# Token-major expert sums, a row-wise second norm and chunked q, k, v between two expert layers

**Trace summary.** One profiled execution on the slowest core, in us unless ns is written; L12 is line 12 of the kernel. 1 busy time (PEld: TensorE's weight loads), 2 busy tenths in 40 slices (PEclk: granted clock), 3 DMA queues, 4 the chain that ended last, 5 costly groups with the idle time before them and its releaser, 6 DMA issues. The chain is left out here.

```text
span 404.6 us, 7906 instructions
## 1 busy us (share of the span) xinstructions
PE 331.8 (82%) x2380; PEld 286.7 (71%) x2380; DVE 220.4 (54%) x593; ACT 210.1 (52%) x550; POOL 178.6 (44%) x202
## 2 busy tenths in 40 slices
PE   2889999999795589999999365989726999999904
PEld 0349999998563378999999142577624999999802
DVE  3536555641377726677776168177684244455416
ACT  4663233334366556776665123557653577766413
POOL 4827852530003277667775200000305777777720
PEclk9999999999998669999999957999966699999955
DMA  7634544522381348821111530000031122111156
GB/s 231 255 61 101 101 90 94 78 39 35 67 382 54 112 145 286 334 64 54 52 48 41 154 75 1 0 0 2 0 104 31 56 54 54 55 54 50 50 151 188
DMA packets 34184, 38.47 MB, mean 95 GB/s; under 512 B 3680, under 2 KB 28640, under 8 KB 33376
## 3 DMA queue, kind: packets, MB, share of 16 engines
q1 hardware_dynamic: 22620, 25.79, 21.7%
q0 software_dynamic: 4096, 8.40, 6.8%
q10 hardware_dynamic: 7428, 3.77, 4.3%
HBM read 24.31 MB, written 7.34 MB: 78 GB/s over the span
## 5 line engine op out<-in xcount | busy, mean ns | idle before, releaser
L1353 PE MATMUL bank<-x_cols,w_block 128*128 x688 | 97.9, 288 | 4.0 <-ACT x_cols L681 3.5
L1353 PEld LDWEIGHTS bank<-x_cols,w_block 128*128 128x128 f32 x688 | 89.0, 202 | 6.6 <-issue 6.3
L509 POOL DMA_INDIRECT x_rows<-tok,token x64 | 60.8, 950 | 51.0 <-DVE dest L960 29.4
L516 POOL DMA_INDIRECT y<-wide,dest x64 | 62.4, 975 | 23.1 <-issue 13.4
L1370 PE MATMUL bank<-w_down,h_cols 128*128 x500 | 69.9, 276 | 1.3 <-DVE wide L1025 1.3
L1370 PEld LDWEIGHTS bank<-w_down,h_cols 128*128 128x128 f32 x500 | 62.5, 192 | 1.9 <-issue 1.7
L1263 PE MATMUL bank<-cmap,cw 128*128 128x112 f32 (+2 forms) x480 | 57.3, 274 | 1.6 <-DMA cmap<-heads 1.6
L1263 PEld LDWEIGHTS bank<-cmap,cw 128*128 128x128 f32 x480 | 55.7, 192 | 3.4 <-DMA cmap<-heads 2.5
L678 ACT ACTIVATE w_block<-w_up 128x512 f32 x86 | 53.5, 622 | 1.1 <-issue 0.8
L321 POOL TENSOR_TENSOR cw<-taps 128x640 f32<-128x640 f32 x24 | 35.8, 1514 | 36.7 <-PE bank L1263 30.6
L503 POOL MEMSET wide<- 128x4096 f32 x2 | 7.0, 3512 | 97.1 <-DVE xs L1106 60.7
(11 more groups left out here) (195 smaller groups left out, 517.4 us busy)
## 6 DMA issues: line engine op xcount, KB each, us to landing
w_up<-in_up_dram SPq DMA_DIRECT2D x4, 1024.0 KB
cmap<-heads SPq DMA_DIRECT2D x48, 64.0 KB
w_up<-in_w_dram SPq DMA_DIRECT2D x1, 2048.0 KB, 7.8
w_down<-in_w_dram SPq DMA_DIRECT2D x1, 2048.0 KB, 13.4
tok<-ln_sq SPq DMA_DIRECT2D x8, 256.0 KB, 2.4
w_down<-in_down_dram SPq DMA_DIRECT2D x4, 512.0 KB
wide<-y SPq DMA_DIRECT2D x8, 256.0 KB, 5.4
ln_sq<-y ACTq DMA_DIRECT2D x8, 256.0 KB, 6.1
```

What stands on the lines that cost most here:

```text
L509: pool.indirect_dma_start(out=x_rows[:, j % RING, :], out_offset=None, in_=tok_dram[r], in_offset=bass.IndirectOffsetOnAxis(ap=token[r][:, ...
L516: pool.indirect_dma_start(out=y_dram[r], in_=y_acc[:, s * C:(s + 1) * C], in_offset=None, out_offset=bass.IndirectOffsetOnAxis(ap=dest[r][ ...
L1353: mm = pe.matmul(bank[2 + j % UPS][:, i * 128:(i + 1) * 128], w_block[:, j % 3, i * 128:(i + 1) * 128], x_cols[:, bass.ds(place[j] & ((NB ...
```

**Old kernel.**

| | us |
|---|---|
| median of three runs | 408.9 (406.47 to 410.2) |
| profiled execution, its own time | 406.32 |
| span of the profiled execution | 404.6 |
| PE (TensorE) busy | 331.8 (82%) |
| DVE (VectorE) busy | 220.4 (54%) |
| ACT (ScalarE) busy | 210.1 (52%) |
| POOL (GpSimd) busy | 178.6 (44%) |

**Reference program.**

```python
x = x + _L0_conv_ref(_ln_c(x), ...)          # linear attention with depthwise convolution
t = _to_tokens(x)
t = t + _L0_ffn_ref(_ln_t(t), ...)           # 8 experts, 2 per token, GELU
x = _from_tokens(t, x)
x = x + _L1_conv_ref(_ln_c(x), ...)          # softmax attention, below
t = _to_tokens(x)
t = t + _L1_ffn_ref(_ln_t(t), ...)           # 16 experts, 2 per token, gated SiLU
x = _from_tokens(t, x)

def _L1_conv_ref(x, wq, bq, wk, bk, wv, bv, wo, bo):
    q, k, v = (_conv1x1(x, w, b).reshape(b_, c, n) for w, b in ((wq, bq), (wk, bk), (wv, bv)))
    scores = jnp.einsum('bcn,bcm->bnm', q, k) / jnp.sqrt(c)
    attn = jax.nn.softmax(scores, axis=-1)
    out = jnp.einsum('bcm,bnm->bcn', v, attn)
    return _conv1x1(out, wo, bo)

def _ln_c(v, eps=1e-06):                     # over the channels of each position
    m, s = jnp.mean(v, axis=1, keepdims=True), jnp.var(v, axis=1, keepdims=True)
    return (v - m) / jnp.sqrt(s + eps)
```

**Modification.** Sums of the experts stay with tokens on the partitions. TensorE turns the residual to rows in PSUM right behind the expert layer's last products, VectorE adds the second weighted row to it, ScalarE weighs the first, and their join makes the new residual: on GpSimd in the first layer, on VectorE in the last. The second norm takes its statistics and its scaling on these rows (GpSimd multiplies by the inverse deviation), and TensorE turns the normalised rows to channels, one chunk at a time; each chunk's queries, keys and values follow at once. In the attention loop two products with the identity put the residual into the PSUM tile that the product with the values is added to, and VectorE's last step only adds the bias. The output is stored token-major, and the host's reshaping follows. TensorE's keep-clock products stand behind the residual's turning.

```diff
                         out_offset=bass.IndirectOffsetOnAxis(ap=dest[r][:, s:s + 1], axis=0))\
                         .then_inc(m.scattered, 16)
+            def join(c):
+                pool.wait_ge(y_weighed, 4 * c + 4)
+                pool.wait_ge(y_added, 4 * c + 4)
+                pool.tensor_tensor(chunk(xs, c), chunk(xc, c), chunk(ln_sq, c), ALU.add).then_inc(x_moe, 1)
+            def normalise(c):
+                inv = ln_r[:, 1, 4 * c:4 * c + 4]
+                pool.wait_ge(ln_inv, c + 1)
+                pool.tensor_tensor(chunk(xc, c).rearrange("p (t c) -> p t c", c=C),
+                                   chunk(xs, c).rearrange("p (t c) -> p t c", c=C),
+                                   inv.unsqueeze(2).broadcast_to([128, 4, C]), ALU.mult).then_inc(ln_norm, 1)
             moe_pool(0, E0)
+            for c in range(NCH + 1):
+                if c < NCH:
+                    join(c)
+                if c >= 1:
+                    normalise(c - 1)
             moe_pool(1, E1)
...
                             act.activation(h_in[:, j % HBUF, 0:F1], bank[2 + j % UPS][:, 0:F1], ACT.Silu)\
                                 .then_inc(m.act, 1)
-            def weigh_first(r, behind=None):
-                y_load(act, r, 1)
-                act.wait_ge(rt_weights, r + 1)
-                for i in range(TT):
+            def weigh_first(r, c):
+                for i in range(4 * c, 4 * c + 4):
                     if i % 4 == 0:
-                        act.wait_ge(y_in[i // 4], 32 * (r + 1))
+                        act.wait_ge(y_in[c], 32 * (r + 1))
                     act.activation(xc[:, i * 128:(i + 1) * 128], xc[:, i * 128:(i + 1) * 128], ACT.Copy,
                                    scale=pair_w[:, 0, i:i + 1]).then_inc(y_weighed, 1)
-                    if behind and i % 4 == 3 and i > 3:
-                        behind(i // 4 - 1)
+            def norm_columns(c):
+                act.wait_ge(ln_turned, c + 1)
+                act.activation(chunk(xn, c), bank[4 + c % 2][:, :], ACT.Copy).then_inc(ln_out, 1)
+            def query_key_copy(c):
+                for j, (dst, b) in enumerate(((sq_q, "bq"), (sq_k, "bk"))):
+                    act.wait_ge(sq_qk_mm, 2 * c + j + 1)
+                    act.activation(chunk(dst, c), bank[6 + j][:, :], ACT.Identity, bias=vec(b)).then_inc(sq_qk_out, 1)
             token_scales(0)
             token_rows(0)
             router_exp(0)
             moe_act(0, E0, NI0)
             load_table(ACT.Sqrt)
-            weigh_first(0, ln_root_of)
-            ln_root_of(NCH - 1)
+            y_load(act, 0, 1)
+            act.wait_ge(rt_weights, 1)
+            weigh_first(0, 0)
+            weigh_first(0, 1)
+            ln_root_of(0)
+            weigh_first(0, 2)
+            weigh_first(0, 3)
+            norm_columns(0)
+            ln_root_of(1)
+            query_key_copy(0)
+            ln_root_of(2)
+            norm_columns(1)
+            query_key_copy(1)
+            ln_root_of(3)
             load_table(ACT.Exp)
-            for c in range(NCH):
-                for j, (dst, b) in enumerate(((sq_q, "bq"), (sq_k, "bk"))):
-                    act.wait_ge(sq_qk_mm, 2 * c + j + 1)
-                    act.activation(chunk(dst, c), bank[4 * j + c % 2][:, :], ACT.Identity,
-                                   bias=vec(b)).then_inc(sq_qk_out, 1)
+            for c in (2, 3):
+                norm_columns(c)
+                query_key_copy(c)
             for i in range(B + 2):
                 if i < B:
                     st = sq_st[:, i % 3, :, :]
...
             token_rows(1)
             router_exp(1)
             moe_act(1, E1, NI1)
-            weigh_first(1)
+            y_load(act, 1, 1)
+            act.wait_ge(rt_weights, 2)
+            for c in range(NCH):
+                weigh_first(1, c)
         @block.vector
...
             def moe_sum(r, c):
+                dve.wait_ge(y_in[c], 32 * (r + 1))
+                dve.wait_ge(y_turned, NCH * r + c + 1)
                 for i in range(4 * c, 4 * c + 4):
                     rows = slice(i * 128, (i + 1) * 128)
-                    dve.wait_ge(y_weighed, TT * r + i + 1)
-                    dve.scalar_tensor_tensor(out=xc[:, rows], in0=ln_sq[:, rows], scalar=pair_w[:, 1, i:i + 1],
-                                             in1=xc[:, rows], op0=ALU.mult, op1=ALU.add).then_inc(y_added, 1)
-            def moe_add(r, c):
-                dve.wait_ge(y_turned, NCH * r + c + 1)
-                dve.tensor_tensor(chunk(xs, c), chunk(xs, c), bank[c][:, :], ALU.add).then_inc(x_moe, 1)
+                    dve.scalar_tensor_tensor(out=ln_sq[:, rows], in0=ln_sq[:, rows], scalar=pair_w[:, 1, i:i + 1],
+                                             in1=bank[c][:, (i % 4) * 128:(i % 4 + 1) * 128],
+                                             op0=ALU.mult, op1=ALU.add).then_inc(y_added, 1)
+            def join_last(c):
+                dve.wait_ge(y_weighed, TT + 4 * c + 4)
+                dve.wait_ge(y_added, TT + 4 * c + 4)
+                dve.tensor_tensor(chunk(xs, c), chunk(xc, c), chunk(ln_sq, c), ALU.add).then_inc(x_moe, 1)
             def ln_stats_of(c):
-                dve.wait_ge(ln_turned, c + 1)
+                dve.wait_ge(x_moe, c + 1)
                 for i in range(4 * c, 4 * c + 4):
-                    dve.bn_stats(x_stat[:, i, :], bank[c][:, (i % 4) * 128:(i % 4 + 1) * 128]).then_inc(ln_stats, 1)
+                    dve.bn_stats(x_stat[:, i, :], xs[:, i * 128:(i + 1) * 128]).then_inc(ln_stats, 1)
                 for i in range(4 * c, 4 * c + 4):
                     dve.wait_ge(ln_stats, i + 1)
                     dve.bn_aggr(x_mv[:, i, :], x_stat[:, i, :]).then_inc(ln_aggr, 1)
-            def ln_diagonals(c):
-                inv = ln_r[:, 1, 4 * c:4 * c + 4]
+            def ln_inverse(c):
                 dve.wait_ge(ln_root, c + 1)
-                dve.reciprocal(inv, ln_r[:, 0, 4 * c:4 * c + 4]).then_inc(ln_inv, 1)
-                dve.wait_ge(ln_inv, 2 * c + 1)
-                if c >= 2:
-                    dve.wait_ge(ln_spread, c - 1)
-                dve.tensor_tensor(ln_diag[:, c % 2, :, :], ident[:, :].unsqueeze(1).broadcast_to([128, 4, 128]),
-                                  inv.unsqueeze(2).broadcast_to([128, 4, 128]), ALU.mult).then_inc(ln_inv, 1)
-            def ln_scale(c):
-                dve.wait_ge(ln_spread, c + 1)
-                dve.tensor_tensor(chunk(xn, c), chunk(xs, c), bank[4 + c][:, :], ALU.mult).then_inc(ln_out, 1)
+                dve.reciprocal(ln_r[:, 1, 4 * c:4 * c + 4], ln_r[:, 0, 4 * c:4 * c + 4]).then_inc(ln_inv, 1)
+            def value_rows(c):
+                dve.wait_ge(sq_v_mm, c + 1)
+                dve.tensor_copy(sq_vT[:, 4 * c:4 * c + 4, :],
+                                bank[c][:, :].rearrange("p (j q) -> p j q", j=4)).then_inc(sq_v_out, 1)
             router(0, E0)
             moe_vector(0, E0, NI0, w_up0)
             dve.wait_ge(rt_weights, 1)
-            for c in range(NCH + 3):
+            for c in range(NCH + 2):
                 if c < NCH:
                     moe_sum(0, c)
                 if 1 <= c <= NCH:
-                    moe_add(0, c - 1)
+                    ln_stats_of(c - 1)
                 if c >= 3:
-                    ln_scale(c - 3)
-                if 2 <= c < NCH + 2:
-                    ln_diagonals(c - 2)
+                    value_rows(c - 3)
                 if 1 <= c <= NCH:
-                    ln_stats_of(c - 1)
-            for g in range(4):
-                dve.wait_ge(sq_v_mm, g + 1)
-                dve.tensor_copy(sq_vT[:, 4 * g:4 * g + 4, :],
-                                bank[V_BANKS[g]][:, :].rearrange("p (j q) -> p j q", j=4)).then_inc(sq_v_out, 1)
+                    ln_inverse(c - 1)
             for i in range(B + 3):
                 if i < B:
                     dve.wait_ge(sq_s, i + 1)
                     dve.tensor_reduce(sq_st[:, i % 3, 0, :], bank[i % 3][:, :].rearrange("p (j m) -> p j m", j=2),
                                       AX.X, ALU.max).then_inc(sq_max, 1)
+                if i == 0:
+                    value_rows(3)
                 if 1 <= i <= B:
                     k = i - 1
                     st = sq_st[:, k % 3, :, :]
...
                     k = i - 3
                     image = xs[:, k * S:(k + 1) * S]
                     dve.wait_ge(sq_mm, k + 1)
-                    dve.scalar_tensor_tensor(out=image, in0=bank[4 + k % 2][:, 0:S], scalar=bvo[:, :], in1=image,
-                                             op0=ALU.add, op1=ALU.add).then_inc(x3_ready, 1)
+                    dve.tensor_scalar(image, bank[4 + k % 2][:, 0:S], bvo[:, :], None, ALU.add).then_inc(x3_ready, 1)
             router(1, E1)
             moe_vector(1, E1, NI1, w_up1)
...
                 if c < NCH:
                     moe_sum(1, c)
                 if c >= 1:
-                    moe_add(1, c - 1)
+                    join_last(c - 1)
         @block.tensor
...
```

(95 more changed lines are left out.)

**Predicted.** Between the expert stages a chain of dependent steps, not one engine, was taken as the bound. Chain -5.5, attention +2.5 and end -0.7 gave -3.7 us, so 405.0, shaded to 404.8 us; range 400.5 to 409.0.

**Effect.** The edit saved 2.8% of the run time.

The kernel after the change takes 397.36 us (median of ten runs, 396.17 to 398.83), the kernel before it 409.23 us (ten runs, 406.10 to 411.66). The ratio is 0.9723, with a 95% interval from 0.9688 to 0.9758: faster by 2.8%, or 11.9 us between the medians. The profiled execution after took 396.65 us, with a span of 394.9 us; before it was 406.32 us, near the fast end of the ten runs, and 404.6 us.

The account below looks back on a forecast made before the run.

Parts of the forecast that it names:

- the term for this stretch: First expert rows' landing to first row maximum: maximum starts near 260 us, 5 us saved, 7 if the clock rises sooner.
- the front: Start of the second norm, after the first expert rows' landing: first turned chunk ready near 239 us.
- GpSimd's passes: Second norm: two added GpSimd passes for each chunk, estimated at 1.2 us for 128x512.
- The clock as the whole reason: Expert rows' landing to first row maximum: time is saved because TensorE's clock rises sooner; forecast 7 us instead of 5.
- Attention's price: Attention loop: two identity products add 0.4 us of TensorE per image, 2.5 us over eight images.
- The end: Kernel's end: no transpose or PSUM pass behind the last chunk's sum, so the last addition comes about 0.7 us earlier.
- The rival forecast: Norm stage: queue order makes products wait, half clock lasts, about 411 us; slower by over 1% given 0.12.

**Why the prediction was wrong.**

**What saved the time.** Queries, keys and values now run beside a shorter norm, and each of the two saves about half. From the landing of the expert rows to the first row maximum the kernel took 34.49 us before and 23.69 us after the change, 10.80 us less, in the two executions profiled first; two more executions of the kernel before took 36.25 and 37.53 us. In one profiled execution each, the shorter norm alone, with q, k and v behind its last chunk, took 29.77 us there (402.39 us in all, against 409.53), and q, k and v by chunk alone, on the old norm, took 30.39 us (403.04 us in all). Against 36.09 us, the mean of the three executions before, that is 6.3 us for the shorter norm, 5.7 us for the chunks and 12.4 us for both. The two alone add up to 12.0 us, so it is not shown that they gain or lose by being together: executions of one kernel differ by more. With the products behind the norm, the last chunk is ready 14.9 us behind the landing and 14.9 us of products and copies follow; with the products between its links it is ready 20.8 us behind the landing (251.48 us), and 2.9 us follow.

**The step that failed** is the term for this stretch. The forecast said that half clock would last until about 250 us and that the first maximum would start near 260 us; it put the saving at 5 us, 7 if the clock rose sooner, and entered 5.5 us in its sum. The maximum started at 254.41 us, and 10.80 us were saved against the very execution that the rows came from. The mechanism and the direction were right and the size was half of the truth; even the 7 us were too little. Two parts of the working were off. Half clock ended before 242 us: the pair of query and key products took 3.71 us once and 1.98 us each of the other three times, where half clock until 250 us would also have slowed the pairs that started at 243.34 and 248.28 us. And the front came sooner: the first turned chunk was ready at 237.49 us (the turn at 236.37 took 1.12 us), not near 239. How the 5.3 us that were missed divide between the two was not tried. The likely reason for the earlier clock is the products that now come chunk by chunk and kept TensorE busy from 238.17 us on: with them behind the norm, half clock lasted past 252 us. GpSimd's passes were sized well: 1.2 us was forecast, the join took 1.26 and the multiplication 1.04 us.

**A second error lay in the base.** The rows came from an execution of 406.32 us, and the sum was taken from the median of 408.9 us as if the two had the same stages. (The sum also slips by 0.2 us: 408.9 less 3.7 is 405.2, not 405.0.) Two more executions of the kernel before, of 409.54 and 409.62 us, needed 36.25 and 37.53 us for the stretch instead of 34.49: the clock rose and fell again, and the eight query and key products took 8.02 and 9.10 us instead of 7.03. Keeping TensorE busy in the stage with 14 more products whose results nobody reads, with nothing else changed, brought the kernel before to 405.18 us from 409.53, although in the traces this was worth only 1.97 us against the first of the three executions. So the traces of the two profiled executions account for 9.7 us, and the other 2.2 us between the medians lie at least in part in the same stretch, which took 1.8 and 3.0 us longer in the other two executions of before (1.0 and 2.1 us of that are query and key products at half clock). Not all of it does: the first expert rows landed 1.1 and 0.5 us later in these two, and over the eight profiled executions of all kernels here that landing falls between 230.72 and 232.78 us. The Trainium skill ("TensorE: Matmul & The Clock Gate", section "Part 1: The HAM clock gate") says of the start of a kernel that the point at which the clock rises differs from run to run of the same kernel. Here, in the middle of one, the three executions differ likewise, with 7.03, 8.02 and 9.10 us for the same eight products.

**The clock as the whole reason** does not hold. With full clock all through the stage the kernel before still needed 32.52 us there, 8.8 us more than the changed kernel with its half clock, and 405.18 us in all against 397.36. The clock is a part of what the kernel before lost, 2 us in its fastest profiled execution and 3.7 to 5.0 us in the other two (36.25 and 37.53 less 32.52). What half clock still costs the kernel after the change was not measured, so the clock's exact share of the gain stays open.

**Attention's price** was right: 2.5 us were forecast for two identity products per image, 2.26 us were measured from the first maximum to the last addition, and the time per image went from 2.24 to 2.61 us. These products hold TensorE for 0.45 us of an image (from 262.28 us to the next product at 262.73), of which 0.37 us shows.

**The end** was right: 0.7 us forecast, 0.76 us measured from the second landing to the last addition. That it fits to 0.1 us is luck, since this stretch took 8.86 to 9.27 us in the three executions before. What follows the last addition, the rest of the store, took 0.21 us longer.

**The rival forecast** (VectorE waits for the values of one chunk before the inverse of another, half clock lasts, and about 411 us come out) named a real wait, but the clock rose during the first of these waits. VectorE sat idle 2.65 and 1.72 us before the first two copies of values, and the third and fourth inverse came 1.06 and 1.17 us behind their roots; with the products behind the norm, both came 0.03 us behind them. The stretch lost nothing by it against the kernel before; what that order still costs was not tried. TensorE's own wait before the third pair of query and key products, 1.53 us, was for ScalarE, which took the fourth chunk's root and loaded its next table (1.28 us at 246.25) ahead of copying the turned third chunk.

The Trainium skill ("GPSIMD Engine Reference", section 3.1) gives 4497 ns for a float32 addition of 2048 columns on GpSimd, which as an estimate by proportion would be 1.12 us for 512. The trace comes near, with 1.26 us for the addition and 1.04 us for the product with a broadcast factor.

**What to carry to other kernels.**

When a stage is a chain of dependent links, ask what stands behind its last link: shortening the chain moves that work forward, and only starting it by chunk hides it. Here each alone was worth about 6 us of the stretch and both about 12. Before adding durations at one clock level, look when the work comes, and give the level a range: query and key products that followed each other had the clock up by the end of their first pair, the norm's short pieces left it at half from about 232 to 248 us in the execution read first, and the same pieces raised it earlier in another. And take the base and the rows from executions of about the same time, or profile the kernel before more than once where its runs spread by more than a per cent.

**What the runs showed of the hardware.**

One and the same piece of work raised the clock in one execution and not in two others. In the kernel before, two groups of turns and a spreading product kept TensorE busy for 3.7 us without a gap, from 239.52, 240.64 and 240.02 us on in its three profiled executions. The granted clock of 244 to 246 us was 0.96 in the second and 0.50 in the first and third.

A clock that had risen fell again at the worst moment: in the third execution of the kernel before it was 1.00 at 250 to 252 us and 0.50 at 254 to 258 us, just as 9.10 us of query and key products began; TensorE had been busy for 1.12 us of the 2 before 252 and for 0.47 us of the 2 before 254. Fill products that stop too early only shift this: in the kernel after the change, thirteen of them in place of four kept the clock at 1.00 until the first turn at 238.26 us, and it was 0.50 at 240 to 242 us, so that the first pair took 3.66 us, against 3.71 us with four.
